# GpSimd's order in a conditioned LoRA kernel: A's copies for quad 2 ahead of the gathers, and two groups of six gathers that wait for the mixing products of quads 0 and 1

## The chip, the cores and the metric

The kernel runs on one core of one Trainium2 chip. The metric is the device time of one execution in microseconds (us), as the median over several runs. Lower is better.

## The reference, cut to what matters

There are 64 samples. Each sample is a matrix x of 32 rows and 512 columns (float32). A condition number picks one of 16 small matrices (32x32) for each sample, and a label picks one of 5 LoRA matrices A (512x32).

```python
W0s = W0[condition]                                  # 64 x 32 x 32, gathered by sample
x = x + einsum('bct,bcd->bdt', x, W0s)               # "mixing": along the 32 rows of a sample
base = einsum('bsi,oi->bso', x, W)                   # W 512 x 512
low = einsum('bsi,bir->bsr', x, A[label])            # A 5 x 512 x 32
delta = einsum('bsr,or->bso', low, Bw) * 0.5         # Bw 512 x 32
out = x + base + delta                               # 64 x 32 x 512
```

## The kernel before, in words

Mixing works along the rows of a sample, and everything after it works along the columns, so the kernel does it last: it first forms u = x (I + W^T) + delta for the unmixed x, and then multiplies by (I + W0s)^T from the other side.

**Tiles and quads.** Four samples make a tile of 128 rows, so there are 16 tiles, and four tiles make a quad (quads 0 to 3). For each tile TensorE does three products for each of four chunks of 128 columns (`main_tile`, L646 to L648: high by high, low by high and high by low halves of the float32 values), and then one product that adds the LoRA part (`delta_tile`, L652). ScalarE and VectorE copy the result from PSUM to `u_sb`. Once the four tiles of a quad are in `u_sb`, `mix_quad` (L657, 16 products of 32x512) mixes them into the banks `p_y`, and raises the semaphore `s_y` by one at its end. Before each mixing stands `low_group` (L626, 64 or 128 small products of 32 columns in the records), which forms low = x A for the next quad and needs `a_sel`, and after it `spread_low` (L635), which needs VectorE's copy `low_rep` (L499) of its result.

**The last two tiles.** Tiles 14 and 15 (`LAST` is 14) are mixed first, as rows, ahead of the mixing of quad 1 (`mix_rows_of_last`, L681, needs `mix_last`). Their results are transposed and then treated like other tiles, without a mixing at the end.

**What TensorE does in order.** Quad 0's tiles; then for k = 1, 2, 3 `begin_quad(k)`: at k = 2 only, `mix_rows_of_last`; `low_group(k+1)`; `mix_quad()` of quad k-1; `spread_low(k+1)`; then the tiles of quad k. So the mixing of quad 0 stands at k = 1, that of quad 1 at k = 2 and that of quad 2 at k = 3. What is left of quad 3 (tiles 12 and 13) is mixed by `mix_two` near the end. Group g = 2, 3, 4 of `low_group` is quad 1, 2, 3.

**What GpSimd does.** All order is written by hand, engine by engine, with semaphores between engines. GpSimd prepares constants and then does three kinds of work for the tiles:
- `gather(t)` (L285): an indirect DMA that fetches tile t's 128 rows of 128 bytes from W0 into `w0_sel` (the profile calls it `w_sel`, and the input `in_L_cond_weights`). It raises `s_w0_in` of its quad, or `s_w0_last` for tiles 14 and 15, when it lands. GpSimd issues the DMA and goes on.
- `select_a(k)` (L294): eight copies of 128x128 from `a_sb` into `a_sel`, for the first half of quad k (ScalarE copies the second half, L398). `positions(k)` loads the eight addresses into registers ahead of it (L262). Copies raise `s_a_pool`, for which `low_group` waits.
- `mix_of(k)` (L301) adds the identity to the gathered matrices of quad k into `mix`, and `mix_of_last()` (L307) does so for tiles 14 and 15 into `mix_last`. `mix` has room for one quad, so `mix_of(k)` waits for `s_y` to reach k, that is, for the mixing of quad k-1. It raises `s_mix`, for which TensorE's `mix_quad` waits.

SyncE's queue issues the loads of x (L199, L224) and the stores of the output (L206).

Of the kernel before, what the change touches and what calls it, by code (L numbers as in the profile page):

```python
# [36 lines left out]
def conditioned_lora_kernel(nc, x, cond, label, W0, W, A, Bw, out):  # L37
    B, S, T = x.shape
    NL, _, R = A.shape
    O = W.shape[0]  # L40
    BT = P // S
    TILES = B // BT
# [12 lines left out]
    LAST = TILES - 2  # L55
# [15 lines left out]
    with ExitStack() as ctx:  # L71
# [6 lines left out]
        def sem(name):  # L78
            return ctx.enter_context(nc.semaphore(name))
# [98 lines left out]
        s_y = sem("s_y")  # L178
# [64 lines left out]
        def _(pool):  # L243
# [15 lines left out]
            def positions(k):  # L259

                first = QS * k
                _, ats = nc.values_load_multi_w_load_instructions(  # L262
                    a_at[0:1, first:first + HS], engines=(mybir.EngineType.Pool,), min_val=0,
                    max_val=(NL - 1) * C * R,
                    skip_runtime_bounds_check_because="the label was clamped to 0..NL-1 on the chip")
                return ats
# [10 lines left out]
            ats = positions(0)  # L277
# [5 lines left out]
            def gather(t):  # L283

                nc.gpsimd.indirect_dma_start(  # L285
                    out=w0_sel[:, t, :], out_offset=None, in_=W0_rows,
                    in_offset=bass.IndirectOffsetOnAxis(ap=w0_row[:, t:t + 1], axis=0),
                ).then_inc(s_w0_in[t // 4] if t < LAST else s_w0_last, 16)

            def select_a(k, ats):  # L290

                first = QS * k
                for i in range(HS):
                    nc.gpsimd.tensor_copy(a_sel[:, first + i], a_sb[:, bass.ds(ats[i], C * R)]).then_inc(s_a_pool, 1)  # L294

            def mix_of(k, n=4):

                pool.wait_ge(s_w0_in[k], 16 * n)
                if k:
                    pool.wait_ge(s_y, k)  # L300
                nc.gpsimd.tensor_tensor(mix[:, 0:n], w0_sel[:, 4 * k:4 * k + n],  # L301
                                        fold_id[:].unsqueeze(1).broadcast_to([P, n, S]), ALU.add).then_inc(s_mix, 1)

            def mix_of_last():

                pool.wait_ge(s_w0_last, 32)
                nc.gpsimd.tensor_tensor(mix_last[:], w0_sel[:, LAST:TILES],  # L307
                                        fold_id[:].unsqueeze(1).broadcast_to([P, 2, S]), ALU.add).then_inc(s_mix_last, 1)
# [15 lines left out]
                gather(t)  # L324
            select_a(1, positions(1))
            mix_of(0)
            for t in range(4, 8):
                gather(t)
            for t in range(LAST, TILES):
                gather(t)  # L330
            select_a(2, positions(2))
            mix_of_last()
            mix_of(1)
            for t in range(8, 12):
                gather(t)
            select_a(3, positions(3))
            mix_of(2)
            for t in range(12, LAST):
                gather(t)
            mix_of(3, LAST - 12)  # L340

        @blk.scalar
        def _(act):
# [43 lines left out]
            def select_a(k):  # L387

                first = QS * k + HS
                if k == 0:  # L390
                    act.wait_ge(s_a_at, 2)
                    act.wait_ge(s_a_in, 16)
                _, ats = nc.values_load_multi_w_load_instructions(
                    a_at[0:1, first:first + HS], engines=(mybir.EngineType.Activation,), min_val=0,
                    max_val=(NL - 1) * C * R,
                    skip_runtime_bounds_check_because="the label was clamped to 0..NL-1 on the chip")
                for i in range(HS):
                    nc.scalar.activation(a_sel[:, first + i], a_sb[:, bass.ds(ats[i], C * R)], COPY).then_inc(s_a_act, 1)  # L398
# [424 lines left out]
```

## Time and profile before

| | us |
|---|---|
| median of 3 runs | 77.34 |
| the runs | 77.12, 77.34, 78.19 |
| the profiled execution, its own time | 77.83 |
| its span, first to last instruction | 76.0 |

The profiled execution took 77.83 us, of which the span of instructions is 76.0 us and 1.83 us lie around it. It is 0.49 us above the median of the runs. All times in the profile's rows are counted from the span's start. A row of the timeline is a run of equal instructions on one engine: start, time from the first one's start to the last one's end, what it writes and reads, and how long the engine stood idle before it.

### The profile page before, as it was taken

To read this page: it belongs to the slowest core of one execution; us is meant where nothing else is said; L and a number is where in the kernel's file an instruction comes from. 1 tells how busy PE (TensorE), PEld (TensorE's weight loads), DVE (VectorE), ACT (ScalarE), POOL (GpSimd) and SP (SyncE) were. 2 spreads that over 40 slices of the span, in tenths; PEclk is the share of its full clock that TensorE was granted. 3 is DMA by queue.
4 is the path that set the end of the run, shared out by engine and by line. 5 is a ranking of instruction groups with operands and counts; after the bars stand their busy time and mean duration, and the time that the engine had idled before them with its cause. 6 is when DMAs were issued, how large, how long until landed. Compare 5 with 4: busy or idle time off the path is not lost.

```text
span 76.0 us, 2432 instructions
## 1 busy us (share of the span) xinstructions
PE 70.7 (93%) x1000; PEld 56.4 (74%) x1000; DVE 41.9 (55%) x67; ACT 35.1 (46%) x84; POOL 32.1 (42%) x74
## 2 busy tenths in 40 slices
PE   4994999999999999999999999999999999999930
PEld 3683899987778748888886858888867688858920
DVE  3017864787999659984963787709006190222220
ACT  1443764494382946274483216526926348014000
POOL 5632879689777799108789028300000100000000
PEclk9999999999999999999999999999999999999999
DMA  0889999148022999207999100039910000599494
GB/s 17 312 281 362 236 210 156 34 92 210 0 50 78 222 320 187 36 9 153 221 225 239 33 13 8 9 65 195 253 47 9 0 0 0 114 193 258 146 236 165
DMA packets 11727, 10.25 MB, mean 135 GB/s; under 512 B 1092, under 2 KB 9028, under 8 KB 11716
## 3 DMA queue, kind: packets, MB, share of 16 engines
q1 hardware_dynamic: 11200, 9.83, 53.1%
q0 software_dynamic: 512, 0.26, 1.9%
q8 instruction: 8, 0.13, 0.7%
q14 instruction: 3, 0.02, 0.1%
q10 hardware_dynamic: 4, 0.00, 0.0%
HBM read 5.90 MB, written 4.19 MB: 133 GB/s over the span
## 4 chain that ended last, share of the span: by engine, by line
PE 86%; DMA 6%; SPq 2%; issue 1%; POOL 1%; DVE 1%
PE p_u L646 17%; PE p_u L647 16%; PE p_u L648 16%; PE p_low L626 9%; DMA w_sb<-in_L_cond_W 6%; PE p_y L657 6%; PE p_u L652 4%; PE p_y L646 3%; PE p_fold L635 3%; PE p_y L648 2%; PE p_y L647 2%; PE p_y L689 2%; PE p_y L681 1%; SPq L215 1%; PE p_fold L698 1%
## 5 line engine op out<-in xcount | busy, mean ns | idle before, releaser
L646 PE MATMUL p_u<-m_hi,xt_hi 128*128 128x512 f32 (+1 forms) x64 | 23.4, 366 | 0.0
L647 PE MATMUL p_u<-m_lo,xt_hi 128*128 128x512 f32 (+1 forms) x64 | 22.8, 356 | 0.0
L648 PE MATMUL p_u<-m_hi,xt_lo 128*128 128x512 f32 (+1 forms) x64 | 22.8, 356 | 0.0
L285 POOL DMA_INDIRECT w_sel<-in_L_cond_weights,w_row x16 | 16.4, 1023 | 4.3 <-issue 4.0
L646 PEld LDWEIGHTS p_u<-m_hi,xt_hi 128*128 128x128 f32 x64 | 12.1, 189 | 2.2 <-issue 0.4
L464 DVE STREAM_TRANSPOSE xt<-x_sb 128x512 f32<-128x512 f32 x12 | 12.9, 1093 | 1.3 <-DMA x_sb<-in_x 1.1
L648 PEld LDWEIGHTS p_u<-m_hi,xt_lo 128*128 128x128 f32 x64 | 12.1, 188 | 1.8
L647 PEld LDWEIGHTS p_u<-m_lo,xt_hi 128*128 128x128 f32 x64 | 12.1, 189 | 1.6
L493 DVE COPY u_sb<-p_u 128x512 f32<-128x512 f32 x6 | 4.1, 691 | 12.7 <-PE p_u L652 12.6
L294 POOL COPY a_sel<-a_sb 128x128 f32 x32 | 8.8, 321 | 0.6 <-DMA a_sb<-in_L_cond_lora_A 0.6
L363 ACT ACTIVATE xt_hi<-xt 128x512 fp32r<-128x512 f32 x12 | 6.8, 622 | 4.4 <-PE p_u L652 4.4
L487 DVE TENSOR_TENSOR xt_lo<-xt,xt_hi 128x512 fp32r<-128x512 f32 x12 | 7.9, 702 | 0.7 <-ACT xt_hi L363 0.6
L301 POOL TENSOR_TENSOR mix<-w_sel,fold_id 128x128 f32<-128x128 f32 (+1 forms) x4 | 1.7, 426 | 15.1 <-PE p_y L657 14.7
L398 ACT ACTIVATE a_sel<-a_sb 128x128 f32 x32 | 6.8, 297 | 1.9 <-issue 1.9
L626 PEld LDWEIGHTS p_low<-a_sel,xt 128*32 128x32 f32 x448 | 5.2, 110 | 2.1 <-issue 1.4
L373 ACT ACTIVATE y_sb<-p_y 128x512 f32<-128x512 f32 x12 | 6.5, 599 | 0.0
L626 PE MATMUL p_low<-a_sel,xt 128*32 128x32 f32 x448 | 6.3, 199 | 0.2
L404 ACT ACTIVATE low_stack<-p_fold 128x512 fp32r<-128x512 f32 (+1 forms) x5 | 2.6, 513 | 8.2 <-PE p_fold L635 8.2
L368 ACT ACTIVATE u_sb<-p_u 128x512 f32<-128x512 f32 x6 | 3.5, 591 | 5.5 <-PE p_u L652 5.5
L652 PE MATMUL p_u<-b_stack,low_stack 128*128 128x512 f32 (+1 forms) x14 | 5.2, 381 | 0.0
L657 PE MATMUL p_y<-u_sb,mix 32*32 32x512 f32 (+1 forms) x128 | 4.7, 545 | 0.0
L506 DVE TENSOR_TENSOR low_stack<-p_fold,low_stack 64x512 fp32r<-64x512 f32 (+1 forms) x5 | 2.9, 587 | 2.7 <-ACT low_stack L404 2.5
(80 smaller groups left out, 79.1 us busy)
## 6 DMA issues: line engine op xcount, KB each, us to landing
x_sb<-in_x SPq DMA_DIRECT2D x24, 128.0 KB, 5.1
out<-y_sb SPq DMA_DIRECT2D x12, 256.0 KB, 4.2
w_sb<-in_L_cond_W SPq DMA_DIRECT2D x4, 256.0 KB, 4.6
x_rows<-in_x SPq DMA_DIRECT2D x2, 256.0 KB, 3.9
x_rows<-in_x SPq DMA_DIRECT2D x1, 512.0 KB, 5.9
out<-y_two SPq DMA_DIRECT2D x4, 128.0 KB, 2.9
a_sb<-in_L_cond_lora_A SPq DMA_DIRECT2D x1, 320.0 KB, 6.3
w_sel<-in_L_cond_weights,w_row POOLq DMA_INDIRECT x16, 4.1
```

What stands on the lines that cost most here:

```text
L285: nc.gpsimd.indirect_dma_start(out=w0_sel[:, t, :], out_offset=None, in_=W0_rows, in_offset=bass.IndirectOffsetOnAxis(ap=w0_row[:, t:t + 1 ...
L294: nc.gpsimd.tensor_copy(a_sel[:, first + i], a_sb[:, bass.ds(ats[i], C * R)]).then_inc(s_a_pool, 1)
L363: nc.scalar.activation(xt_hi[:, slot, :, P * u:P * (u + 1)], full, COPY).then_inc(s_xhi, 1)
L398: nc.scalar.activation(a_sel[:, first + i], a_sb[:, bass.ds(ats[i], C * R)], COPY).then_inc(s_a_act, 1)
L464: nc.vector.transpose(xt[:, slot, u].rearrange("p c (b s) -> p c b s", s=S), x_sb[:, slot, u].rearrange("p b (i c) -> p c b i", c=C)).then ...
L487: nc.vector.tensor_tensor(xt_lo[:, slot, :, cols], full, xt_hi[:, slot, :, cols].bitcast(F32), ALU.subtract).then_inc(s_xlo, 1)
L626: last = mm(p_low[S * b:S * (b + 1), R * at:R * (at + 1)], xt_of(t)[:, c, S * b:S * (b + 1)], a_sel[:, BT * t + b, R * c:R * (c + 1)], sta ...
L646: mm(to, xt_hi[:, slot, c, rows], m_hi[:, c, cols], start=(c == 0 and half != 1), stop=False)
L647: mm(to, xt_hi[:, slot, c, rows], m_lo[:, c, cols], start=False, stop=False)
L648: mm(to, xt_lo[:, slot, c, rows], m_hi[:, c, cols], start=False, stop=False)
L652: mm(bank[:, cols], low_stack[:, P * u:P * (u + 1)], b_stack[:, cols], start=False, stop=True).then_inc(s_u, 1)
L657: return mm(to[S * j:S * (j + 1), cols], mix[S * i:S * (i + 1), tile], u_sb[S * i:S * (i + 1), tile, at], start=True, stop=True)
```

## The change

Only the order of GpSimd's work after `mix_of(0)` is changed, and two waits are new. Six gathers (tiles 14, 15, 4 to 7, in this order) now stand behind the copies for quad 2 and behind a wait for the mixing of quad 0 (`s_y` 1). The copies for quad 3 stand ahead of `mix_of(1)`. The last six gathers (tiles 8 to 13) stand in one group behind `mix_of(1)` and a wait for the mixing of quad 1 (`s_y` 2). The registers for the copies of quad 3 are loaded ahead of the first wait.

```diff
             mix_of(0)
+            select_a(2, positions(2))
+            ats = positions(3)
+            pool.wait_ge(s_y, 1)
+            gather(LAST)
+            gather(LAST + 1)
             for t in range(4, 8):
                 gather(t)
-            for t in range(LAST, TILES):
+            mix_of_last()
+            select_a(3, ats)
+            mix_of(1)
+            pool.wait_ge(s_y, 2)
+            for t in range(8, LAST):
                 gather(t)
-            select_a(2, positions(2))
-            mix_of_last()
-            mix_of(1)
-            for t in range(8, 12):
-                gather(t)
-            select_a(3, positions(3))
             mix_of(2)
-            for t in range(12, LAST):
-                gather(t)
             mix_of(3, LAST - 12)
```

On GpSimd, from the addition for quad 0 (the L301 that waits for `s_w0_in0`) on, the order before starts so (ISA is the register move ahead of each copy):

```order
L301 TENSOR_TENSOR mix<-w_sel,fold_id 128x128 [waits s_w0_in0]
L285 DMA w_sel<-in_L_cond_weights,w_row 128x32 x6
L262 TENSOR_LOAD a_at
L294 ISA
L294 COPY a_sel<-a_sb 128x128
```

and now, with the copies first, the gathers behind the new wait stand here:

```order
L294 ISA
L294 COPY a_sel<-a_sb 128x128
L262 TENSOR_LOAD a_at
L285 DMA w_sel<-in_L_cond_weights,w_row 128x32 [waits s_y]
L285 DMA w_sel<-in_L_cond_weights,w_row 128x32 x5
L307 TENSOR_TENSOR mix_last<-w_sel,fold_id 128x64 [waits s_w0_last]
L294 ISA
```

The six gathers of L285 stood directly behind the addition for quad 0, and now stand behind the last of the eight copies for quad 2 and behind a register load more; `mix_last` comes directly behind them, ahead of the copies for quad 3.

On GpSimd too, the second half of its order: before, the additions for tiles 14 and 15 and for quad 1 are followed by four gathers, and two more stand between the last two additions:

```order
L307 TENSOR_TENSOR mix_last<-w_sel,fold_id 128x64 [waits s_w0_last]
L301 TENSOR_TENSOR mix<-w_sel,fold_id 128x128 [waits s_y,s_w0_in1]
L285 DMA w_sel<-in_L_cond_weights,w_row 128x32 x4
...
L301 TENSOR_TENSOR mix<-w_sel,fold_id 128x128 [waits s_y,s_w0_in2]
L285 DMA w_sel<-in_L_cond_weights,w_row 128x32 x2
L301 TENSOR_TENSOR mix<-w_sel,fold_id 128x64 [waits s_y,s_w0_in3]
```

and now:

```order
L294 COPY a_sel<-a_sb 128x128
L301 TENSOR_TENSOR mix<-w_sel,fold_id 128x128 [waits s_y,s_w0_in1]
L285 DMA w_sel<-in_L_cond_weights,w_row 128x32 [waits s_y]
L285 DMA w_sel<-in_L_cond_weights,w_row 128x32 x5
L301 TENSOR_TENSOR mix<-w_sel,fold_id 128x128 [waits s_y,s_w0_in2]
L301 TENSOR_TENSOR mix<-w_sel,fold_id 128x64 [waits s_y,s_w0_in3]
```

The addition for quad 1 (the L301 that waits for `s_w0_in1`) now stands behind the copies for quad 3, and the addition for quad 2 (`s_w0_in2`) directly behind six gathers. Nothing moved on TensorE: its waits for this work stand, as before, ahead of L681 (for `s_mix_last`) and ahead of each mixing L657 (for `s_mix`).

## Rows read from the trace of the kernel before

**Rows 1.** The page: busy time by engine, and TensorE's granted clock in 40 slices

```profile
PE 70.7 (93%) x1000; PEld 56.4 (74%) x1000; DVE 41.9 (55%) x67; ACT 35.1 (46%) x84; POOL 32.1 (42%) x74
...
PEclk9999999999999999999999999999999999999999
```

**Rows 2.** The chain that ended last, share of the span by engine

```profile
PE 86%; DMA 6%; SPq 2%; issue 1%; POOL 1%; DVE 1%
```

**Rows 3.** Timeline of TensorE at the small products and the mixings

```profile
22.81 0.38 PE L635 MATMUL p_fold<-ident,low_rep 128*128 128x128 f32 x2
...
24.97 1.87 PE L626 MATMUL p_low<-a_sel,xt 128*32 128x32 f32 x128
26.81 1.73 PE L657 MATMUL p_y<-u_sb,mix 32*32 32x512 f32 x32
...
40.96 1.07 PE L681 MATMUL p_y<-x_rows,mix_last 32*32 32x128 f32 x64
41.96 1.64 PE L626 MATMUL p_low<-a_sel,xt 128*32 128x32 f32 x128
43.56 1.15 PE L657 MATMUL p_y<-u_sb,mix 32*32 32x512 f32 x32
...
58.34 1.14 PE L657 MATMUL p_y<-u_sb,mix 32*32 32x512 f32 x32
...
67.28 0.71 PE L657 MATMUL p_y<-u_sb,mix 32*32 32x256 f32 x32
```

**Rows 4.** Timeline of GpSimd from the addition for quad 0 on

```profile
19.87 0.46 POOL L301 TENSOR_TENSOR mix<-w_sel,fold_id 128x128 f32<-128x128 f32 x1 [0.39 <-DMA w_sel<-in_L_cond_weights,w_row]
20.48 0.99 POOL L285 DMA_INDIRECT w_sel<-in_L_cond_weights,w_row  x1
...
26.79 0.95 POOL L285 DMA_INDIRECT w_sel<-in_L_cond_weights,w_row  x1 [0.31 <-issue]
27.74 2.95 POOL L294 COPY a_sel<-a_sb 128x128 f32 x8
34.16 0.32 POOL L307 TENSOR_TENSOR mix_last<-w_sel,fold_id 128x64 f32<-128x64 f32 x1 [3.47 <-DMA w_sel<-in_L_cond_weights,w_row]
34.45 0.46 POOL L301 TENSOR_TENSOR mix<-w_sel,fold_id 128x128 f32<-128x128 f32 x1
...
39.93 1.94 POOL L294 COPY a_sel<-a_sb 128x128 f32 x8
44.99 0.46 POOL L301 TENSOR_TENSOR mix<-w_sel,fold_id 128x128 f32<-128x128 f32 x1 [3.12 <-PE p_y L657]
...
59.78 0.32 POOL L301 TENSOR_TENSOR mix<-w_sel,fold_id 128x64 f32<-128x64 f32 x1 [11.57 <-PE p_y L657]
```

**Rows 5.** All 16 gathers: duration on GpSimd, and time from issue to landing

```profile
L285 POOL DMA_INDIRECT w_sel<-in_L_cond_weights,w_row x16: 943/948/1356, 12.2 to 46.9; - x16
...
DMA to landing us min/median/max: 2.4/4.1/7.3
```

**Rows 6.** Timeline of VectorE

```profile
19.34 2.11 DVE L464 STREAM_TRANSPOSE xt<-x_sb 128x512 f32<-128x512 f32 x2
...
22.09 0.41 DVE L499 COPY low_rep<-p_low 128x256 f32<-128x256 f32 x1
...
27.52 0.69 DVE L499 COPY low_rep<-p_low 128x512 f32<-128x512 f32 x1 [1.61 <-PE p_low L626]
28.13 1.46 DVE L487 TENSOR_TENSOR xt_lo<-xt,xt_hi 128x512 fp32r<-128x512 f32 x2
```

**Rows 7.** Stretches: us, busy PE, PEld, DVE, ACT, POOL (count), clock, DMA share, GB/s

```profile
26.80:28.50 1.70, 1.70 (x36) 0.65 (x33) 0.98 (x2) 0.72 (x2) 1.70 (x4) 1.00 1.02 325
...
43.50:44.60 1.10, 1.10 (x44) 0.27 (x32) 0.96 (x2) 0.00 (x0) 0.00 (x0) 1.00 0.07 15
```

**Rows 8.** SyncE's queue: stores and loads of x

```profile
33.83 2.87 SPq L206 DMA_DIRECT2D out<-y_sb  x4
36.75 3.55 SPq L199 DMA_DIRECT2D x_sb<-in_x  x4
```

## The prediction, made before the changed kernel was run

> **What bounds the kernel now.** I read the page's busy times first: TensorE is busy for 70.7 of the 76.0 us, at full granted clock in all 40 slices [rows 1], and GpSimd for 32.1 us. So a gain has to come out of TensorE's own time. The chain of waits says the same: 86% of the span is TensorE, and GpSimd holds 1% of it [rows 2]. The copies, gathers and additions that the change moves are therefore not on the path before. What GpSimd can still do is arrive too late, so the working is a table of dates: for each thing that it makes, when it is ready and when TensorE asks for it. The dates at which TensorE asks are in its timeline: 40.96 for `mix_last` (L681), 43.56 for the addition of quad 1, 58.34 for that of quad 2, 67.28 for that of tiles 12 and 13 [rows 3].
>
> The same timeline holds one oddity, which is the only place where I see something to win. The mixing of quad 0 takes 1.73 us, and those of quads 1 and 2, which are the same instructions, take 1.15 and 1.14; the small products ahead of it take 1.87 us against 1.64 [rows 3]. Together 0.58 + 0.23 = 0.81 us. GpSimd issues a gather just then, from 26.79 to 27.74 [rows 4], and in the later mixings it issues none.
>
> **The first gathers (new wait for quad 0's mixing).** That mixing ends at 26.81 + 1.73 = 28.54 [rows 3]. How long GpSimd takes to react is seen at quad 1: its mixing ends at 43.56 + 1.15 = 44.71 [rows 3] and the addition that waited for it starts at 44.99 [rows 4], 0.28 later. So the first gather starts at 28.8 instead of 20.48. Six gathers started from 20.48 to 26.79 [rows 4], a period of 6.31 / 5 = 1.26 us. The sixth, tile 7's, then starts at 28.8 + 6.3 = 35.1 and GpSimd is free at 36.1. The upper bound is the longest gather, 1.36 us [rows 5], with the gap of 0.31 [rows 4]: 1.67 each, so that the sixth starts at 37.2 and ends at 38.5. I take 1.26, since the median of all 16 is 0.95 [rows 5]. What is queued behind the wait on GpSimd is everything else that it does: both additions and quad 3's copies.
>
> **`mix_last`.** Tile 15's gather, the second, starts at 30.1. From issue to landing the gathers took 2.4 to 7.3 us, median 4.1 [rows 5]; 7.3 was that of 26.79, whose addition began at 34.16 after 3.47 us of idle [rows 4]. So it has landed by 34.2 (37.8 at the bounds, 28.8 + 1.67 + 7.3), and since `mix_last` stands behind the sixth gather, it starts at 36.1 and ends at 36.4 (38.8 at the bounds). TensorE asks at 40.96 [rows 3]: 4.5 us of cover remain (2.1 at the bounds). Before there were 6.5. Cost nothing.
>
> **Quad 3's copies, moved ahead of the addition for quad 1.** Eight copies take 1.94 us (39.93) or 2.95 us (27.74) [rows 4]. They end at 36.4 + 1.9 = 38.4, or 38.8 + 2.95 = 41.8 at the bounds. They are asked for by the small products before 58.34, so they have no deadline of their own; what matters is that the addition waits behind them.
>
> **The addition for quad 1.** It needs tile 7's gather landed: 35.1 + 4.1 = 39.2, and it takes 0.46 [rows 4], so it is ready at 39.7, where it was ready at 34.9 before. TensorE asks at 43.56 [rows 3]: 3.9 us of cover. The stores of quad 0 (33.83) and four loads of x (36.75 to 40.3) [rows 8] share the queues in this stretch; I take the median landing all the same, as four gathers were issued between 34.9 and 39.9 before too, among the 16 of that median [rows 4, 5]. With all bounds together (start 37.2, landing 7.3, addition 0.46) it is ready at 44.9, 1.4 us late. That is the third rival.
>
> **The last six gathers.** They wait for the mixing that ends at 44.71, start at 45.0 instead of 35.05 and end at 45.0 + 6.3 + 0.95 = 52.3. Tile 11's, the fourth, starts at 48.8 and lands at 52.9; the addition for quad 2 is ready at 53.4, against 58.34 [rows 3]: 4.9 us of cover. At the bounds (1.67 each, 7.3) it is 45.0 + 5.0 + 7.3 + 0.5 = 57.8, still in time. Tile 13's lands at 55.4 (60.7 at the bounds); its addition, at 59.78 before [rows 4], waits for quad 2's mixing anyway, and is asked for at 67.28 [rows 3]. Cost nothing.
>
> **Quad 2's copies, moved forward** from 27.74 to about 20.6, and 1.94 long there. What they might disturb is VectorE. In the old place they and VectorE's pair of two-operand subtractions at 28.13 [rows 6] ran together, and the copies took 2.95 us instead of 1.94. In the new place VectorE transposes (19.34 to 21.45) and copies out of PSUM. The addition at 19.87 lay inside the transposes and took its usual 0.46 [rows 4, 6], so I take 1.94 us and no effect on VectorE. The bound: its copy `low_rep` ends at 22.09 + 0.41 = 22.50, and TensorE asks at 22.81 [rows 3, 6], so 0.31 us are spare. If VectorE lost as much as GpSimd gained in the old place, 2.95 - 1.94 = 1.0 us, TensorE would stand 0.7 us. Lower bound nothing.
>
> **The sum.** Against the profiled execution: 77.83 us, change 0. That execution is 0.49 us above the median of the runs, so the forecast is the median, **77.3 us**.
>
> **Rival 1: the mixing of quad 0 gets its 0.8 us back.** In favour: the gather's time on GpSimd begins with the mixing, and in the new order GpSimd does nothing from about 22.6 to 28.8. Against: the load of the DMA engines is as different between these places as GpSimd is. Their share is 1.02 with 325 GB/s in the slow mixing and 0.07 with 15 GB/s in the fast one of quad 1, and ScalarE is busy for 0.72 us in the first and idle in the other [rows 7]. x's loads stay where they are. The slow mixing also lasts as long as VectorE's copy, which begins at 27.52, long after the small products' records end at 26.84 [rows 3, 6]: something in TensorE itself was behind. Price: 0.58 us, with the small products 0.81, so 77.34 - 0.6 = 76.7 (76.5 with both). Since DMA, ScalarE and GpSimd all differ at once between the slow and the fast mixing, and a gather of 16 KB is the smallest of the three loads, I give it less than half of the chance of the forecast. The Trainium skill ("SBUF — State Buffer", section "Who interferes with whom") has a rule against this rival: TensorE has read ports of its own, DMA contends with no compute engine, and only VectorE and GpSimd share a pair of ports. By that rule the change takes nothing from the mixing, and the sum stays at 77.3 rather than 76.7. The slow mixing of 1.73 us shows that something slows it, and no row here shows the ports.
>
> **Rival 2: half of it, or noise of another kind.** Under 0.4 us either way, 76.9 to 77.7: not told apart from the forecast by the spread of the runs (77.12 to 78.19), and counted with it. That the change does not do what it says can be excluded for the order, and nearly for the waits: GpSimd reaches the first at about 22.6 and the second at about 39.7, some 6 and 5 us ahead of the mixings that they wait for.
>
> **Rival 3: the addition for quad 1 comes too late, and the kernel is slower.** Place: TensorE's mixing at 43.56, waiting for `s_mix`. It decides where tile 7's gather lands later than 43.1, that is 8.0 us after its issue at 35.1, or 5.9 us after one at 37.2. For it: stores and loads fill this stretch, and with the loads one gather took 7.3 us. Against: it needs slow issues and a slow landing at once; only one of the 16 took 7.3. Price: each us later costs one; at the bounds 1.4, so 78.7, and 79.1 if the landing is a further 0.4 later. Beyond 1.5 us it would count as slower by over 2%. The same sign has the bound of quad 2's copies, 0.7 us: 78.0. The Trainium skill ("SBUF — State Buffer", section "SBUF: two separate sides") warns here: a VectorE operation in a two-port mode, such as a float32 copy within SBUF, keeps GpSimd from writing a gather's descriptors; a neighbouring section of the page (on the bandwidth pool) gives 0.62 us alone and 3.1 us beside such a copy. If all six gathers met that, an estimate from that page is 28.8 + 5 x 3.4 = 45.8 for the sixth, and some 84 us in all. The trace speaks against it: of 16 gathers beside all kinds of VectorE work the longest took 1.36 us [rows 5], and the upper bound above uses that.
>
> **Chances.** Forecast (with rival 2) 0.62; rival 1 0.28; a stall of rival 3's kind or of the copies 0.10, of which 0.04 by over 1.5 us. The range goes from rival 1 with both its terms, a little below for the spread of 0.2 seen under the median, 76.3, to rival 3's lesser part, 78.3. 2% of 77.34 is 1.55 us, about what a measurement of this kernel can tell from no change; no case for a gain reaches it. Faster by over 2%: 0.03, for what I don't see. Within 2%: 0.93. Slower: 0.04.
>
> **What the profile after would show.** GpSimd idle before a gather at about 28.8, released by the mixing, for some 6 us, and again before one at about 45.0 for some 5 us; copies for quad 2 in 1.9 us, not 2.95; `mix_last` at about 36.1, the addition of quad 1 at about 39.2, that of quad 2 at about 52.9; no idle on TensorE ahead of L681 or L657 that GpSimd ended. The first mixing at 1.73 us says forecast, at 1.15 us rival 1, and then the later rows of TensorE all stand 0.6 us earlier. Idle time ahead of L657 at 43.56 says rival 3. The forecast is wrong too if the spread of single executions moves, since the stretches where gathers and loads of x meet change.

## The result: 1.9% faster in the first comparison, where no change was forecast, and the profile after

The changed kernel took 75.94 us (median of 10 runs, 75.48 to 77.09), the kernel before 77.41 us beside it (76.75 to 78.82). The ratio is 0.9807, with a 95% interval of 0.9758 to 0.9856. The forecast was 77.3 us with a range of 76.3 to 78.3, and the time lies under it. Some executions of every kernel take longer than the rest, part of them at a lower granted clock: the medians here are over all executions, the ratios leave the long ones out, and the profiles of five experiments (`no_second_wait`, `dummy_loads`, `fourth_gather_later`, `late_store`, `late_store_and_fourth`) are of long ones, so that only durations of short stretches are read from them.

The same changed kernel was timed twice more, each time against new runs of the kernel before: 0.9955 (0.9899 to 1.0011) and 0.9884 (0.9828 to 0.9940). The kernel before, built again and timed against itself, gave 1.0126 (1.0042 to 1.0211), from two executions. So one such ratio can be off by a good 1%, whatever its interval says. The mean of the three is 0.988, some 0.9 us.

The page of the changed kernel, busy time by engine, and its chain that ended last:

```profile
PE 69.1 (93%) x1000; PEld 55.1 (75%) x1000; DVE 42.4 (57%) x67; ACT 34.9 (47%) x84; POOL 32.0 (43%) x74
...
PE 87%; DMA 6%; SPq 2%; POOL 1%; DVE 1%; issue 1%
```

TensorE has the same instructions and 1.6 us less busy time than in [rows 1]. It is still 87% of the chain. The saving is inside TensorE's "busy" time, not in idle time that some wait ended. Where it is, its timeline after shows, beside [rows 3]:

```profile
19.97 0.76 PE L627 MATMUL p_low<-a_sel,xt 128*32 128x32 f32 x64
...
24.57 1.37 PE L627 MATMUL p_low<-a_sel,xt 128*32 128x32 f32 x128
25.87 1.14 PE L658 MATMUL p_y<-u_sb,mix 32*32 32x512 f32 x32
...
39.35 1.07 PE L682 MATMUL p_y<-x_rows,mix_last 32*32 32x128 f32 x64
40.34 1.55 PE L627 MATMUL p_low<-a_sel,xt 128*32 128x32 f32 x128
41.92 1.15 PE L658 MATMUL p_y<-u_sb,mix 32*32 32x512 f32 x32
...
56.70 1.14 PE L658 MATMUL p_y<-u_sb,mix 32*32 32x512 f32 x32
```

The small products of quad 1 take 1.37 us instead of 1.87 and the mixing of quad 0 takes 1.14 instead of 1.73. From the start of the one to the end of the other it is 2.44 us instead of 3.57, 1.13 us less. The small products before them take 0.76. The row of the kernel before, which [rows 3] did not hold, is:

```profile
20.21 1.18 PE L626 MATMUL p_low<-a_sel,xt 128*32 128x32 f32 x64
```

Of these 0.42 us only 0.18 arrive at the next small products (they start 0.40 earlier, and 0.22 of that was there from the first products on, from an earlier start), since TensorE then waits for VectorE's `low_rep`. So in this pair of profiles 1.13 + 0.18 = 1.31 us come from these two places. By the small products of quad 2 the lead is 1.62 us (41.96 to 40.34), of which 0.22 is the start. The spans differ by 2.1 us; the last 0.45 of that comes after the last copy, in the stores' way home, where nothing was changed.

GpSimd's timeline after, beside [rows 4], has the dates that the prediction gave:

```profile
20.41 1.94 POOL L294 COPY a_sel<-a_sb 128x128 f32 x8 [0.21 <-issue]
27.43 1.30 POOL L285 DMA_INDIRECT w_sel<-in_L_cond_weights,w_row  x1 [5.09 <-PE p_y L658]
...
35.08 0.80 POOL L307 TENSOR_TENSOR mix_last<-w_sel,fold_id 128x64 f32<-128x64 f32 x1
35.83 1.94 POOL L294 COPY a_sel<-a_sb 128x128 f32 x8
38.23 0.46 POOL L301 TENSOR_TENSOR mix<-w_sel,fold_id 128x128 f32<-128x128 f32 x1 [0.46 <-DMA w_sel<-in_L_cond_weights,w_row]
43.47 0.99 POOL L285 DMA_INDIRECT w_sel<-in_L_cond_weights,w_row  x1 [4.78 <-PE p_y L658]
...
50.92 0.73 POOL L301 TENSOR_TENSOR mix<-w_sel,fold_id 128x128 f32<-128x128 f32 x1
```

`mix_last` is ready at 35.9 and wanted at 39.35; the addition for quad 1 at 38.7 and wanted at 41.92; that for quad 2 at 51.7 and wanted at 56.70. The cover is 3.5, 3.2 and 5.0 us, where 4.5, 3.9 and 4.9 were worked out. The only waits of TensorE that GpSimd ends lie in the setup, before 8 us (for `w_sb`, 0.2 us), and the kernel before has them too.

### The profile page after: what moved, and what is told of

The parts are those of the page before. It is cut to its first block, busy times and chain, and to the rows that moved or that the text cites. A ratio compares the mean times of both kernels' runs of the same rounds, so it can differ in the third digit from the quotient of the medians.

```text
span 73.9 us, 2432 instructions
## 1 busy us (share of the span) xinstructions
PE 69.1 (93%) x1000; PEld 55.1 (75%) x1000; DVE 42.4 (57%) x67; ACT 34.9 (47%) x84; POOL 32.0 (43%) x74
## 4 chain that ended last, share of the span: by engine, by line
PE 87%; DMA 6%; SPq 2%; POOL 1%; DVE 1%; issue 1%
PE p_u L647 17%; PE p_u L649 17%; PE p_u L648 17%; PE p_low L627 8%; DMA w_sb<-in_L_cond_W 6%; PE p_y L658 5%; PE p_u L653 4%; PE p_fold L636 3%; PE p_y L647 3%; PE p_y L649 3%; PE p_y L648 3%; PE p_y L690 2%; PE p_y L682 1%; SPq L215 1%; PE p_fold L699 1%; PE p_low L649 1%
## 5 line engine op out<-in xcount | busy, mean ns | idle before, releaser
L285 POOL DMA_INDIRECT w_sel<-in_L_cond_weights,w_row x16 | 16.5, 1033 | 14.0 <-PE p_y L658 9.9
L488 DVE TENSOR_TENSOR xt_lo<-xt,xt_hi 128x512 fp32r<-128x512 f32 x12 | 8.4, 745 | 0.8 <-ACT xt_hi L364 0.7
L294 POOL COPY a_sel<-a_sb 128x128 f32 x32 | 7.7, 289 | 0.8 <-DMA a_sb<-in_L_cond_lora_A 0.5
L627 PEld LDWEIGHTS p_low<-a_sel,xt 128*32 128x32 f32 x448 | 4.7, 110 | 1.6 <-issue 1.3
L627 PE MATMUL p_low<-a_sel,xt 128*32 128x32 f32 x448 | 5.4, 199 | 0.0
L301 POOL TENSOR_TENSOR mix<-w_sel,fold_id 128x128 f32<-128x128 f32 (+1 forms) x4 | 2.0, 493 | 7.4 <-PE p_y L658 6.5
L658 PE MATMUL p_y<-u_sb,mix 32*32 32x512 f32 (+1 forms) x128 | 4.1, 546 | 0.0
```

Source lines behind the costliest of these rows:

```text
L285: nc.gpsimd.indirect_dma_start(out=w0_sel[:, t, :], out_offset=None, in_=W0_rows, in_offset=bass.IndirectOffsetOnAxis(ap=w0_row[:, t:t + 1 ...
L488: nc.vector.tensor_tensor(xt_lo[:, slot, :, cols], full, xt_hi[:, slot, :, cols].bitcast(F32), ALU.subtract).then_inc(s_xlo, 1)
L627: last = mm(p_low[S * b:S * (b + 1), R * at:R * (at + 1)], xt_of(t)[:, c, S * b:S * (b + 1)], a_sel[:, BT * t + b, R * c:R * (c + 1)], sta ...
L658: return mm(to[S * j:S * (j + 1), cols], mix[S * i:S * (i + 1), tile], u_sb[S * i:S * (i + 1), tile, at], start=True, stop=True)
```

## The experiments

Sixteen runs stand under fourteen numbers. Theory A is that a gather on GpSimd holds up TensorE's short products. Each is told with the edit against the kernel that its expectation names. "Stretch 1" below is the time from the start of the small products of quad 1 to the end of the mixing of quad 0. Most kernels here differ in time by no more than a ratio can be off, so the argument rests on such stretches in the profiles, and the ratios are given beside them.

**1. Without the first wait.**

```diff
-            pool.wait_ge(s_y, 1)
```

> The changed kernel without its first new wait: the six gathers follow the copies for quad 2 at once, from about 22.5 to 30.0 us, so over the small products before the mixing of quad 0 (24.6) and over that mixing (25.9). Theory A (a gather on GpSimd holds up TensorE's short products): the products of quad 1 grow from 1.37 to about 1.8 us and the mixing from 1.14 to about 1.7, and about 0.8 to 1.0 us of the gain are lost, so about 76.6 with 75.7 for the changed kernel. Those before main tile 3 (19.97) keep their 0.76. Rival B (the slow copies and VectorE's subtractions side by side were the cost): nothing is lost, 75.7.

Median 77.0 us, ratio 0.9885 (0.9787 to 0.9983). TensorE's timeline:

```profile
24.41 2.04 PE L626 MATMUL p_low<-a_sel,xt 128*32 128x32 f32 x128
```

The mixing takes 1.15, and stretch 1 is 3.13 us. The small products grew by 0.67, under the gathers of 24.28 and 25.53, as theory A has it. The mixing did not grow, where theory A had 1.7, though a gather started at 26.78. By then there was little left to hold up: the last product of the mixing starts at 26.94, 0.16 us after the gather. The copies for quad 2 lay early here too (1.94 us), so the slow copies beside VectorE were not the cost.

**2. Without the second wait.**

```diff
-            pool.wait_ge(s_y, 2)
```

> The changed kernel without its second new wait: the last six gathers follow the addition for quad 1 at once, from about 38.7 to 46.2 us, over the last rows of tiles 14 and 15 (39.4), the small products of quad 2 (40.3) and the mixing of quad 1 (41.9), at a place where none of the two kernels has a gather. Theory A: these stretches, 1.07, 1.55 and 1.15 us in the changed kernel, grow by 0.6 to 1.2 us in all, and the kernel takes about 76.5. Rival B, or a cause that belongs to the place of quad 0's mixing (the loads of x that fill the queues there): no change, 75.7.

Median 77.56 us, ratio 0.9989 (0.9917 to 1.0061), as the kernel before, where about 76.5 was expected. This is the same cause at a new place. TensorE's and GpSimd's timelines of this kernel:

```profile
40.88 1.27 PE L681 MATMUL p_y<-x_rows,mix_last 32*32 32x128 f32 x64
42.08 1.94 PE L626 MATMUL p_low<-a_sel,xt 128*32 128x32 f32 x128
44.00 1.70 PE L657 MATMUL p_y<-u_sb,mix 32*32 32x512 f32 x32
```

```profile
42.75 0.95 POOL L285 DMA_INDIRECT w_sel<-in_L_cond_weights,w_row  x1 [0.30 <-issue]
44.00 0.94 POOL L285 DMA_INDIRECT w_sel<-in_L_cond_weights,w_row  x1 [0.30 <-issue]
```

The three stretches take 1.27, 1.94 and 1.70 us where the changed kernel has 1.07, 1.55 and 1.15, and from the first start to the last end 4.82 us instead of 3.72. TensorE's granted clock is 1.00 over these stretches (40.8 to 45.2), and stretch 1 of the same profile takes 2.45 us. The mixing of quad 1 now looks as that of quad 0 did before. So the loss does not belong to the place of quad 0's mixing.

**3. The first wait alone, added to the kernel before.**

```diff
             mix_of(0)
+            pool.wait_ge(s_y, 1)
             for t in range(4, 8):
                 gather(t)
```

> The kernel before with one line more: the wait for the mixing of quad 0 ahead of its six gathers; nothing else is moved. Theory A: all of the early gain is there (small products 0.76 and 1.37, mixing 1.14: 1.4 us less by 27 us), but the four gathers for quad 2 now follow the addition of quad 1 at about 38.3 and run over the products of quad 2 and the mixing of quad 1, which gives back 0.6 to 1.0: 76.4 to 76.8. A theory in which the early copies matter: no early gain, about 77.4 or more.

Median 78.22 us, ratio 1.0135 (1.0058 to 1.0212), where 76.4 to 76.8 us was expected. So nothing is won; that it is slower than the kernel before is not shown, since that kernel gave 1.0126 against itself, and the spans of the two profiles are equal (76.0 us). Stretch 1 is 2.43 us, so one wait does win the early part. But the chain of waits shows a new thing in the small products of quad 2:

```profile
40.40 0.56 PE p_low L627 x31
40.96 0.06 issue
41.02 0.61 PE p_low L627 x23
41.63 1.47 issue
43.10 0.65 PE p_low L627 x42
```

TensorE stands for 1.47 us with nothing that it waits for in the program. Runs 9 to 13 take this up.

**4. The second half alone, in the kernel before.**

```diff
-            mix_of(1)
-            for t in range(8, 12):
-                gather(t)
             select_a(3, positions(3))
+            mix_of(1)
+            pool.wait_ge(s_y, 2)
+            for t in range(8, LAST):
+                gather(t)
             mix_of(2)
-            for t in range(12, LAST):
-                gather(t)
```

> The kernel before with only the second half of the change: copies for quad 3 ahead of the addition of quad 1, and the last six gathers behind a wait for the mixing of quad 1. Theory A: no gather of either order lies over a small product or a mixing after 29 us, so nothing moves: 77.3, as the kernel before. A rival in which the late part gives some of the gain: 76.5 to 77.0.

Median 77.57 us, ratio 1.0020 (0.9960 to 1.0081): nothing moved. Stretch 1 is 3.45 us, as before. The second half wins nothing by itself; run 2 shows what it is needed for.

**5. Copies on GpSimd in the place of the gathers.**

```diff
+            for i in range(19):
+                nc.gpsimd.tensor_copy(junk[:, i], a_sb[:, 0:J]).then_inc(s_junk, 1)
             pool.wait_ge(s_y, 1)
```

> The changed kernel with 19 further copies of 128x128 on GpSimd, into a buffer that nobody reads, between the copies for quad 2 and the first wait: GpSimd is busy from about 22.5 to 27.0 us, over the small products of quad 1 and the mixing of quad 0, with no gather among them. Theory A1 (it is the gather's own work that holds up TensorE): nothing changes there, 1.37 and 1.14 us, 75.7. Theory A2 (any work on GpSimd does it): the two stretches grow by 0.6 to 0.8 us, 76.4 or more.

Median 76.36 us, ratio 0.9861 (0.9764 to 0.9958). Stretch 1 is 2.45 us, though GpSimd copied without a break from 22.42 to 27.99:

```profile
22.42 5.57 POOL L332 COPY junk<-a_sb 128x128 f32<-128x128 f32 x19
```

```profile
24.08 1.36 PE L631 MATMUL p_low<-a_sel,xt 128*32 128x32 f32 x128
```

So it is not that GpSimd works at all.

**6. Gathers that nobody needs, in the same place.**

```diff
+            for i in range(4):
+                nc.gpsimd.indirect_dma_start(
+                    out=junk[:, i], out_offset=None, in_=W0_rows,
+                    in_offset=bass.IndirectOffsetOnAxis(ap=w0_row[:, i:i + 1], axis=0)).then_inc(s_junk, 16)
             pool.wait_ge(s_y, 1)
```

> The changed kernel with four further gathers, into a buffer that nobody reads, at the same place: GpSimd issues them from about 22.4 to 27.4 us, over the small products of quad 1 and the mixing of quad 0. The real gathers stay behind their wait. Theory A1 and A2: the products grow from 1.37 to about 1.8 and the mixing from 1.14 to about 1.7, 76.5 to 76.8. A theory by which the place of the real six, or what lands late, was the cost: 75.7.

Median 77.24 us, ratio 0.9930 (0.9826 to 1.0034). Stretch 1 is 3.11 us: the small products take 2.05 us, and the mixing 1.14, not the 1.7 that was expected, since its last product starts 0.2 us after the gather of 26.85. GpSimd's timeline (one of the three gathers over the stretch; the others start at 24.35 and 26.85), and the chain of waits on TensorE:

```profile
25.60 0.94 POOL L332 DMA_INDIRECT junk<-in_L_cond_weights,w_row  x1 [0.30 <-issue]
```

```profile
24.59 1.13 PE p_low L634 x86
25.72 0.04 issue
25.75 0.40 PE p_low L634 x11
26.15 0.08 issue
26.23 0.33 PE p_low L634 x8
```

The two small stops end 0.15 and 0.63 us after the gather at 25.60 starts. In the kernel before the same two stood at the gather of 25.54:

```profile
25.04 0.61 PE p_low L626 x45
25.65 0.00 issue
25.65 0.49 PE p_low L626 x19
26.14 0.04 issue
26.18 0.65 PE p_low L626 x27
```

They end 0.11 and 0.64 us after its start. The "issue" shown is only what is left after the last product's own time of about 0.2 us. From start to start, products that otherwise follow each other every 0.01 us on average stand 0.23 and 0.28 us apart at these two stops (25.52 to 25.75 and 25.95 to 26.23). Beside the small products of `changed_third`, start by start, those here fall behind by 0.68 us: 0.08 under the gather of 24.35, and 0.60 under that of 25.60. So the gather of 25.60 costs 0.6 us, and that of 24.35, which starts before these products, next to nothing. In all five profiles with gathers over these products, the first 40 of the 128 products, some 0.4 us, lose nothing.

**7. The same bytes from SyncE's queue.**

```diff
             load_next(4)
+            for i in range(6):
+                sp.dma_start(junk[:, i], W0_rows[0:P]).then_inc(s_junk, 16)
```

> The changed kernel with six further plain loads of a gather's size (128 rows of 128 bytes of W0, into a buffer that nobody reads) on SyncE's queue, at about 24.0 to 26.3 us, so that their packets lie beside the products of quad 1 and the mixing of quad 0; GpSimd does nothing there. Theory A1 and A2: no change, 75.7. Theory B2 (the small packets of a gather disturb TensorE, whoever issues them): the two stretches grow by 0.4 us or more.

Median 77.63 us, no ratio (the fastest took 75.61). Stretch 1, here from 25.90 on, is 2.44 us with the six loads issued from 25.10 to 28.33 beside it:

```profile
25.10 3.23 SPq L226 DMA_DIRECT2D junk<-in_L_cond_weights  x6
```

The same bytes in plain loads do not do it.

**8. Plain loads issued by GpSimd: four, and then ten.**

```diff
+            for i in range(10):
+                pool.dma_start(junk[:, i], W0_rows[0:P]).then_inc(s_junk, 16)
             pool.wait_ge(s_y, 1)
```

> The changed kernel with four plain loads (128 rows of 128 bytes, into a buffer that nobody reads) issued by GpSimd between the copies for quad 2 and the first wait, where the four further gathers stood in an earlier run and held up the small products of quad 1 by 0.7 us. If any DMA that GpSimd issues does this, they grow from 1.37 to about 2.0 us and 0.7 us are lost. If it needs the indirect form, nothing changes.

The four ended at 24.52, as the small products began at 24.34, so this run told nothing (ratio 0.9891, 0.9781 to 1.0001).

> The changed kernel with ten plain loads (128 rows of 128 bytes, into a buffer that nobody reads) issued by GpSimd between the copies for quad 2 and the first wait. Four took 2.22 us and ended as the small products of quad 1 began, so ten reach from about 22.3 to 27.8 us, over those products and the mixing of quad 0. If any DMA issued by GpSimd holds TensorE up, the products grow from 1.37 to 1.8 us or more, or the mixing from 1.14. If it needs the indirect form, both stay.

Median 76.23 us, ratio 0.9895 (0.9825 to 0.9965). GpSimd's and TensorE's timelines:

```profile
22.61 5.39 POOL L332 DMA_DIRECT2D junk<-in_L_cond_weights  x10
```

```profile
24.21 1.36 PE L632 MATMUL p_low<-a_sel,xt 128*32 128x32 f32 x128
```

The mixing takes 1.14. Ten plain DMAs issued by GpSimd over the whole stretch cost nothing (2.43 us). Of the DMAs that were tried, only the indirect form does it.

**9. Tile 3's gather behind the copies for quad 1.**

```diff
-            for t in range(4):
+            for t in range(3):
                 gather(t)
             select_a(1, positions(1))
+            gather(3)
```

> The changed kernel with tile 3's gather behind the copies for quad 1 (at about 17.5 us) instead of ahead of them (15.87), so that no gather starts during the first small products (15.4 to 16.4). Theory A: these, whose record took about 1.03 us with a pause of 0.2, take 0.8, and the kernel gains 0.1 to 0.2 us, 75.5. If the pause stays, the gather at 15.87 was not its cause.

Median 77.3 us, ratio 0.9802 (0.9673 to 0.9931, from two executions). The first small products take 0.76 us against 1.01 in the changed kernel's first profile. But later profiles of the changed kernel have 0.76 there as well, with that gather at 16.19 and 16.25 instead of 15.87: by the starts of the single products, the pause is a gap from 15.79 to 16.00, which ends 0.1 us after that gather's start, and these products are all started by 16.03 in the later profiles. A gather that starts early in these 64 products, or ahead of them, shows nothing at all. In the second profile of the kernel before (run 14) one lies over most of them, and they keep their 0.76 us:

```profile
15.34 0.76 PE L626 MATMUL p_low<-a_sel,xt 128*32 128x32 f32 x64
```

```profile
15.50 1.16 POOL L285 DMA_INDIRECT w_sel<-in_L_cond_weights,w_row  x1 [0.30 <-issue]
```

The same is seen with gathers at 15.26 (`dummy_gathers`), 16.85 (`no_second_wait`) and 17.31 (`late_store`). So a stop shows where short products have already run for some 0.5 us, and not in their first 0.4 us. That TensorE then still works off instructions passed on before would explain this, and is not shown.

And this kernel, with no gather anywhere near, had a stop of 1.09 us in the small products of quad 2.

**10 to 13. The stop in the small products of quad 2.** It always stands at the same product, behind the 76th. Theory F is that TensorE waits there for its instructions.

> The changed kernel once more, beside the next ones. Its small products and mixings (0.76, 1.37, 1.14 us) should read as in its first profile, since no gather lies over them. What may differ is the pause in the middle of the small products of quad 2, always at the same instruction, which the profiles so far show at anything from nothing to 1.5 us. Theory F (it ends some 1.3 us after a 16 KB block of TensorE's instructions has been fetched, and the fetch is late when stores and loads of x fill the queues): here too it ends 1.3 to 1.5 us after that block. Rival (it belongs to the gathers): no relation to the block.

Median 76.55 us, ratio 0.9955 (0.9899 to 1.0011); stretch 1 is 2.45 us and the stop 0.36. The block of instructions was fetched from 38.86 to 40.03, and the stop ends at 41.54, 1.5 us later, as theory F has it.

```diff
-            store(0)
             load_next(6)
+            sp.wait_ge(s_y, 2)
+            store(0)
             store(1)
```

> The changed kernel with SyncE's stores of quad 0 moved from about 32 us to behind the loads of x for tiles 12 and 13 and behind the mixing of quad 1 (about 43 us), so that the queues are nearly empty when TensorE's block of instructions is fetched at about 39 us. Theory F: the block comes earlier, the pause in the small products of quad 2 is gone, and 0.1 to 0.5 us are gained over the changed kernel, with a smaller spread. Rival: the pause stays at 0.16 to 0.45 us and nothing is gained.

Median 77.19 us, ratio 0.9806 (0.9674 to 0.9937, from two executions; the fastest took 75.22). The small products of quad 2 take 1.36 us without a stop.

> Both remaining edits on top of the changed kernel: the stores of quad 0 later, and tile 3's gather behind the copies for quad 1. Theory A for the gather: the first small products take 0.76 us instead of 1.01, theory F for the store: no pause in those of quad 2. Together 0.3 to 0.7 us under the changed kernel, about 75.3 where that has 75.7. The rivals give the time of the changed kernel.

Median 76.6 us, no ratio (the fastest took 74.84). The small products of quad 2 again take 1.36 us, the first ones 0.81.

> The changed kernel as it is, timed beside the next one. Small products of quad 1 and mixing of quad 0 in 1.37 and 1.14 us again; 75.7 to 76.5.

> The changed kernel with the stores of quad 0 behind the mixing of quad 1 and with tile 3's gather behind the copies for quad 1, timed beside the changed kernel. By the traces so far the pause in the small products of quad 2 goes (0.2 to 0.6 us) and that of the first small products (0 to 0.25 us): 0.2 to 0.8 us under the changed kernel. If nothing is gained, the pauses were hidden or are given back at the mixing, which then waits for the transposes of the last two tiles.

The last two were timed side by side: the changed kernel 76.16 us, ratio 0.9884 (0.9828 to 0.9940); with both edits 75.71 us, ratio 0.9848 (0.9788 to 0.9908). That is 0.45 us less at the median, six executions each (75.73 to 76.52, and 75.28 to 76.33), and their intervals overlap: likely better, not shown to be. The chain of waits of the changed kernel, and of the one with both edits:

```profile
40.22 0.86 PE p_low L627 x59
41.08 0.64 issue
41.71 0.65 PE p_low L627 x42
```

```profile
40.01 0.02 issue
40.04 1.32 DVE xt_last L473 x2
41.36 0.14 issue
41.50 1.15 PE p_y L660 x32
```

The stop of 0.64 us is gone, and behind it VectorE's transposes of the last two tiles come last: of the stop only a part is won. When a 16 KB block of TensorE's instructions was fetched is read from the DMA view over one stretch of time. In the kernel with both edits the row (packets, MB, share of the DMA engines' time) is in the stretch 36.0 to 37.5 us, in the changed kernel in 38.5 to 39.5, and in run 3 in 40.0 to 41.0:

```profile
q8 instruction: 1, 0.02, 4.0%
```

This one is of the kernel with both edits; the two others differ in the share alone. The stops are nothing, 0.64 and 1.47 us: the later the block, the longer the stop. The packets' own dates say it more closely. In all seven profiles whose timeline shows the stop (0.17 to 1.47 us) it ends 1.3 to 1.5 us after the block has come, and in the six where it is missing, the same product starts 1.7 us or more after the block. With the megabyte of stores moved away, the block is fetched 2.7 to 2.8 us ahead of the first of these small products (three profiles), against 1.1 to 1.5 in the three of the changed kernel. The stores are not all of it: run 1, run 4 and run 14 left them where they were, the block came 1.9 to 2.5 us ahead, and there was no stop. What the loads of x do to it was not tested. The changed kernel's first profile fits (block in 38.5 to 39.5, products 1.55 us instead of 1.36). The Trainium skill ("Runtime: NRT & Kernel Launch", section "Instruction fetch mechanics") says that TensorE's instructions come in 16 KB blocks over a queue of their own, ahead of need and mostly hidden. The size agrees with these rows (0.02 MB a packet); that it is hidden does not hold at this place, where 0.17 to 1.47 us showed.

**14. The kernel before once more.**

> The kernel before once more, for a second trace. Theory A: pauses of about 0.2 us, one 0.1 and one 0.6 us after the start of each gather that lies over small products or the mixing of quad 0, so that both together take 3.1 us or more (3.5 in the first trace) where the changed kernel takes 2.4. Rival: the pauses of the first trace were of that execution alone.

Median 78.27 us, ratio 1.0126 against the other runs of itself (1.0042 to 1.0211). Its stretch 1 (small products 1.99 us, mixing 1.45) is 3.37 us, with gathers at 24.56 and 25.81. The pauses of stretch 1 are of the kernel, not of one execution.

**All of them in one table.** "Gathers over it" are those of GpSimd that start or run in stretch 1.

| kernel | ratio to before | stretch 1, us | gathers over it |
|---|---|---|---|
| before, two profiles | 1, 1.0126 | 3.57, 3.37 | yes |
| second half alone | 1.0020 | 3.45 | yes |
| changed, without the first wait | 0.9885 | 3.13 | yes |
| changed, four further gathers | 0.9930 | 3.11 | yes |
| changed, three profiles | 0.9807, 0.9955, 0.9884 | 2.44, 2.45, 2.44 | no |
| first wait alone | 1.0135 | 2.43 | no |
| changed, without the second wait | 0.9989 | 2.45 | no, but over the next |
| changed, 19 copies | 0.9861 | 2.45 | no |
| changed, four plain loads of GpSimd | 0.9891 | 2.44 | no |
| changed, ten plain loads of GpSimd | 0.9895 | 2.43 | no |
| changed, six loads of SyncE | none | 2.44 | no |
| changed, tile 3's gather later | 0.9802 | 2.44 | no |
| changed, stores later | 0.9806 | 2.43 | no |
| both edits, two profiles | none, 0.9848 | 2.43, 2.43 | no |

## Why the prediction was wrong

**The step that failed** is the sum, "change 0": what the gathers cost TensorE in its short products was put at nothing there, and left to rival 1, "the mixing of quad 0 gets its 0.8 us back", with a chance of 0.28. The place was right and its rows had been found. The reason against it was that DMA, ScalarE and GpSimd all differ at once between the slow and the fast mixing, and that a gather is the smallest load of the three. That is a reason not to know, and it was used as a reason for no change. The working also began by taking the gathers off the path, since GpSimd holds 1% of the chain [rows 2]. That share did not hold what they cost: the stops are counted nearly all as TensorE's own busy time, which fell from 70.7 to 69.1 us. The changed kernel's own row for the mixing of quad 0 (us, busy PE, PEld, DVE, ACT and POOL, clock, DMA share, GB/s, as in [rows 7]) takes two of the three away:

```profile
25.90:27.00 1.10, 1.10 (x37) 0.26 (x34) 1.02 (x2) 1.10 (x3) 0.00 (x0) 1.00 0.89 283
```

The DMA engines are nearly as loaded as in the slow mixing (0.89 against 1.02) and ScalarE is busy throughout, and still the mixing takes 1.14 us; only GpSimd is idle. Runs 5 to 8 then take GpSimd's work apart: its copies, its plain DMAs and the same bytes on another queue cost nothing, gathers cost 0.67 us.

**The rule on ports.** The Trainium skill ("SBUF — State Buffer", section "Who interferes with whom") was weighed as speaking against this rival, since TensorE has ports of its own. For the copies and the loads the runs agree with it (2.43 to 2.45 us). But the stops in the chain of waits are named "issue": the profile shows nothing there that TensorE waits for. That what is late is the passing on of instructions, and not data at a port, fits this and is not shown. The step from a rule on ports to "the change takes nothing from the mixing" was the mistake, and the measured 0.67 us of run 6 decides.

**The price was too small as well.** It was 0.58 us for the mixing and 0.23 for the small products, 0.81 in all; measured were 0.93 (3.37 to 2.44) and 1.13 (3.57 to 2.44). The 0.23 compared the small products of quad 1 (1.87) with those of quad 2 (1.64) as if these were clean [rows 3]. They were not: they hold the stop at the instruction block, and clean they take 1.36. And the small products at 20.21 were left out of the sum, where another 0.18 us arrived at the next ones. So the time fell under the range. The two later timings of the same kernel had medians of 76.16 and 76.55 us, one under the range's end of 76.3 and one inside it: how far the range missed is in part chance.

**What the prediction had right.** The dates on GpSimd, each 1.0 to 1.5 us early, mostly since TensorE's mixings end some 1.5 us earlier: first gather 28.8 forecast, 27.43 measured, 0.42 us after the mixing's end, where 0.28 was taken; sixth gather's end 36.1 against 35.06; addition of quad 1 ready at 39.7 against 38.7; the last six from 45.0 to 52.3 against 43.47 to 50.9; the copies for quad 2, as forecast, in 1.94 us. Rival 3 did not come true: no wait of TensorE ahead of L682 or L658 is ended by GpSimd. That a moved gather would cost nothing in its new place is right for the long products: with the gathers from 27.43 to 35.1 over them, TensorE's timeline in the changed kernel is as even as where there are none.

```profile
30.19 0.39 PE L653 MATMUL p_u<-b_stack,low_stack 128*128 128x512 f32 x1
33.13 0.39 PE L653 MATMUL p_u<-b_stack,low_stack 128*128 128x512 f32 x1
...
39.03 0.39 PE L653 MATMUL p_u<-b_stack,low_stack 128*128 128x512 f32 x1
```

One tile takes 2.94 us with gathers over all of it (30.19 to 33.13) and 2.95 without (36.08, whose row is left out, to 39.03).

**The chances.** A gain of over 2% was given 0.03, from the spread of the runs and from a price of 0.8 us. That the measured 1.9% lies just inside 2% is no merit of the working, as the price behind it was too small.

**What stays open.** Why an indirect DMA holds up TensorE's instructions, and a plain one issued by the same engine does not. The runs show the two stops of a gather, about 0.1 and 0.6 us after its start, where short products have run for 0.5 us or more, and nothing of what passes between the engines then. Open too is how much of the measured 0.9807 belongs to the change: the profiles give 0.9 to 1.3 us by place, the three ratios 0.35 to 1.5 us.

## What to carry to other kernels

Where TensorE works through many short products, look at what GpSimd gathers in the same microseconds, even if no semaphore joins the two: put indirect DMAs over the long products, and have them wait for the end of the short ones. One wait moves the whole rest of a queue, though: alone it won nothing here (1.0135), and it paid only with the later gathers moved as well. And when the same instructions take longer in one place than in another, price that gap against the cleanest instance in the whole trace, not the next one.

## What the runs showed of the hardware that was not expected

- A gather of 128 rows of 128 bytes, 0.94 us on GpSimd, stopped TensorE's short products twice, by 0.2 to 0.3 us each time, about 0.1 and 0.6 us after its start: 0.60 us for one gather (run 6). In the first 0.4 us of a stretch of short products nothing was lost, and long products (0.23 us each) don't show it.
- Nineteen copies of 128x128 on GpSimd, or ten plain loads that it issued at 0.54 us each (5.39 for ten), stopped nothing.
- TensorE stood for 0.17 to 1.47 us in the middle of 128 small products, each time until 1.3 to 1.5 us after a 16 KB block of its instructions had come; with 1 MB of stores moved away the block came earlier, and it did not stand.
- The same kernel, built again and timed beside itself, came out 1.3% apart (two executions of one, seven of the other).
